# Attention and a routed feed-forward layer on one core: order of index, weight rounding and split, one-matmul range, last expert by halves

### Which function is being tuned?

```python
def balanced_assignment(scores):
    T, E = scores.shape
    C = T // E
    taken = jnp.zeros((T,), dtype=bool)
    parts = []
    for e in range(E):
        s = jnp.where(taken, -jnp.inf, scores[:, e])
        _, idx = jax.lax.top_k(s, C)
        parts.append(idx)
        taken = taken.at[idx].set(True)
    return jnp.concatenate(parts)
...
feat = x.reshape(-1, D)
norm = layer_norm(feat, ln_g, ln_b)
scores = norm @ centroids.T
sort_by_expert = balanced_assignment(scores)
routed = feat[sort_by_expert].reshape(E, C, D)
h = layer_norm(routed, ln_g, ln_b)
h = gelu(jnp.einsum('ecd,edf->ecf', h, w1) + b1[:, None, :])
h = jnp.einsum('ecf,efd->ecd', h, w2) + b2[:, None, :]
out = routed + h
# out goes back to the tokens' places, and x is added
```

### Which lines change?

`ahead` now has each INDEX right behind its RANK, LEAD falls from 17 to 13, and the SPLIT of expert 0 stands behind the next COUNT. ScalarE rounds w1 of experts 0 and 1 at the start, and that of expert e + 2 in the second half of expert e's DOWN pieces. GpSimd makes the low parts of expert 0 ahead of its loop, and those of expert e + 1 only when the SPLIT of expert e is done. The range of the scores is found with one matmul of all ones against a diagonal matrix in the place of a transpose and a broadcasting matmul, only expert 0's scores are scaled at once, and some small set-up moves into the attention. A Gelu without use is run ahead of the experts. The last expert's halves go to two PSUM banks, and each half has its own addition and scatter.

```diff
@@ -41,10 +41,10 @@
     HOT_PIECES = 2
     SPLIT_AT = 6
     COUNT_PARTS = 4
-    INDEX_AT = 2
-    LEAD = 17
+    LEAD = 13
     PASSES = {"GATHERED": 4.0, "UP": 6.0, "DOWN": 8.0}
     OWN_AFTER = {"COUNT": 13.0, "RANK": 25.0, "INDEX": 0.0}
+    EARLY_COUNT = 9.0
     GATHER_AT = 3
     XN_PIECES = 7
     POOL_ROOTS = NB - 5
@@
-        big2 = sb("big2", [1, 2])
+        big_diag = nT[:, 0, 0, :]
+        big2 = sb("big2", [P, 2])
@@ -267,14 +269,8 @@
         ahead = []
         for e in range(E):
             if e < E - 1:
-                for k in range(NPASS):
-                    ahead.append(("COUNT", e, k))
-                    if e >= 1 and k == INDEX_AT:
-                        ahead.append(("INDEX", e - 1, 0))
-            else:
-                ahead.append(("INDEX", e - 1, 0))
-            ahead.append(("RANK", e, 0))
-        ahead.append(("INDEX", E - 1, 0))
+                ahead += [("COUNT", e, k) for k in range(NPASS)]
+            ahead += [("RANK", e, 0), ("INDEX", e, 0)]
         own = [("GATHERED", 0, 0)]
         for e in range(E):
             own += [("UP", e, f) for f in range(FC)]
@@ -282,12 +278,12 @@
                 own.append(("DOWN", e, n))
                 if n == GATHER_AT and e + 1 < E:
                     own.append(("GATHERED", e + 1, 0))
-        expert_order, done, due, finished = [], 0, 0.0, []
+        expert_order, done, due, finished, split = [], 0, 0.0, [], []
         for n, step in enumerate(ahead):
-            expert_order += finished + [step]
-            finished = []
+            expert_order += finished + [step] + split
+            finished, split = [], []
             if n >= LEAD:
-                due += OWN_AFTER[step[0]]
+                due += EARLY_COUNT if step[0] == "COUNT" and step[1] == 1 else OWN_AFTER[step[0]]
             while done < len(own) and PASSES[own[done][0]] / 2 <= due:
                 piece = own[done]
                 due -= PASSES[piece[0]]
@@ -295,8 +291,11 @@
                 expert_order.append(piece)
                 if piece[0] == "DOWN" and piece[2] == FC - 1:
                     finished.append(("RES", piece[1], 0))
-                if piece[0] == "GATHERED" and piece[1] == 0 or piece[0] == "DOWN" and piece[2] == SPLIT_AT and piece[1] + 1 < E:
-                    expert_order.append(("SPLIT", piece[1] + (piece[0] == "DOWN"), 0))
+                if piece[0] == "GATHERED" and piece[1] == 0:
+                    split.append(("SPLIT", 0, 0))
+                    due = min(due, 0.0)
+                if piece[0] == "DOWN" and piece[2] == SPLIT_AT and piece[1] + 1 < E:
+                    expert_order.append(("SPLIT", piece[1] + 1, 0))
         for piece in own[done:]:
             expert_order.append(piece)
             if piece[0] == "DOWN" and piece[2] == 1:
@@ -526,12 +525,23 @@
             def scatter(e):
                 pool.wait_ge(res_ready, e + 1)
                 for h in range(2):
+                    if e == E - 1 and h == 1:
+                        pool.wait_ge(res_ready, E + 1)
                     pool.indirect_dma_start(out_f, bass.IndirectOffsetOnAxis(ap=idx[:, e % IS, h:h + 1], axis=0),
                                             res[:, e % 2, h, :], None).then_inc(out_done[e % 2], 16)
 
             for s in range(2):
                 pool.wait_ge(rows_out[s], 16 * (NB // 2))
             pool.wait_ge(b2_in, 16)
+            def split_w1(e):
+                for c in range(W1_PIECES):
+                    pool.wait_ge(w1_rounded, W1_PIECES * e + c + 1)
+                    if c == 0 and e >= 2:
+                        pool.wait_ge(up_full, FC * (e - 1))
+                    pool.tensor_tensor(w1_piece(w1_lo[e % 2], c), w1_piece(w1_sb[e % NW], c),
+                                       w1_piece(w1_hi[e % 2], c).bitcast(F32), ALU.subtract).then_inc(w1_split, 1)
+
+            split_w1(0)
             for e in range(E):
                 s = e % GR
                 pool.wait_ge(idx_ready, e + 1)
@@ -542,15 +552,12 @@
                                             bass.IndirectOffsetOnAxis(ap=idx[:, e % IS, h:h + 1], axis=0)).then_inc(got_in[s], 16)
                 if e >= 2:
                     scatter(e - 2)
-                for c in range(W1_PIECES):
-                    pool.wait_ge(w1_rounded, W1_PIECES * e + c + 1)
-                    if c == 0 and e >= 2:
-                        pool.wait_ge(up_full, FC * (e - 1))
-                    pool.tensor_tensor(w1_piece(w1_lo[e % 2], c), w1_piece(w1_sb[e % NW], c),
-                                       w1_piece(w1_hi[e % 2], c).bitcast(F32), ALU.subtract).then_inc(w1_split, 1)
                 pool.wait_ge(got_in[s], 32 * (e // GR + 1))
                 pool.tensor_tensor(got[s][:, :, D:], got[s][:, :, D:], b2_bc[:, e, :].unsqueeze(1).broadcast_to([P, 2, D]),
                                    ALU.add).then_inc(base_ready, 1)
+                if e + 1 < E:
+                    pool.wait_ge(hT_split, e + 1)
+                    split_w1(e + 1)
             for e in range(E - 2, E):
                 scatter(e)
             for s in range(2):
@@ -654,8 +661,10 @@
                 act.copy(w1_piece(w1_hi[e % 2], c), w1_piece(w1_sb[e % NW], c)).then_inc(w1_rounded, 1)
 
             act.wait_ge(st_full, NQ * NB)
-            for c in range(W1_PIECES):
-                round_w1(0, c)
+            for e in range(2):
+                for c in range(W1_PIECES):
+                    round_w1(e, c)
+            act.activation(warm[:, :], vec_cols[:, 0:1], ACT.Gelu_apprx_tanh)
             for what, e, f in expert_order:
                 if what == "INDEX":
 
@@ -679,8 +688,9 @@
                         act.wait_ge(down_full, e)
                     act.activation(hid[:, f, :], bank[4 + n % 2][:, 0:CAP], ACT.Gelu_apprx_tanh,
                                    bias=vec_cols[:, n:n + 1]).then_inc(gelu_done, 1)
-                    if e + 1 < E and f % 2 == 1:
-                        round_w1(e + 1, f // 2)
+                elif what == "DOWN" and f >= FC - W1_PIECES and e + 2 < E:
+
+                    round_w1(e + 2, f - (FC - W1_PIECES))
 
 
         @block.vector
@@ -778,6 +788,15 @@
                     dve.tensor_reduce(mx[:, i % 2, sub * HQ:(sub + 1) * HQ],
                                       s_bank[n % 2][:, :].rearrange("p (h k) -> p h k", h=HQ),
                                       AX.X, ALU.max).then_inc(max_done, 1)
+                elif what == "QUAD" and i == NB and sub == 0:
+
+                    dve.wait_ge(consts, 8)
+                    dve.wait_ge(max_done, NQ * NB)
+                    seq(dve.memset(scan[:, 0:1], FAR))
+                    seq(dve.memset(lim, 0.0))
+                    seq(dve.tensor_scalar(thr0[:, :], thr_iota[:, :], -HALF, None, ALU.add))
+                    seq(dve.tensor_scalar(thr[:, :], thr_iota[:, :], 0.5 / HALF, None, ALU.mult))
+                    seq(dve.tensor_copy(tok_f, tok_val[:, :]))
                 elif what == "MM":
                     dve.wait_ge(max_done, NQ * (i + 1))
                     seq(dve.tensor_scalar(mm[:, i % 2, 0, :], mx[:, i % 2, :], -1.0, None, ALU.mult))
@@ -845,31 +864,22 @@
 
 
             dve.wait_ge(free, frees["dve"])
-            dve.tensor_reduce(big1[:, :], sc[:, :, :].rearrange("p e b -> p (e b)"), AX.X, ALU.max,
-                              apply_absolute_value=True).then_inc(rt_dve, 1)
-            seq(dve.memset(scan[:, 0:1], FAR))
+            seq(dve.tensor_reduce(big1[:, :], sc[:, :, :].rearrange("p e b -> p (e b)"), AX.X, ALU.max,
+                                  apply_absolute_value=True))
+            seq.wait()
+            dve.tensor_scalar(big_diag, ident[:, :], big1[:, 0:1], None, ALU.mult).then_inc(rt_dve, 1)
             dve.wait_ge(rt_pe, 1)
-            seq(dve.memset(lim, 0.0))
-            seq(dve.tensor_reduce(big2[:, 0:1], count_bank[0:1, 0:P], AX.X, ALU.max))
+            seq(dve.tensor_reduce(big2[:, 0:1], count_bank[:, 0:P], AX.X, ALU.max))
             seq.wait()
             seq(dve.tensor_scalar(big2[:, 1:2].bitcast(U32), big2[:, 0:1].bitcast(U32), 0x7F800000, None, ALU.bitwise_and))
             seq.wait()
-            dve.tensor_scalar(big2[:, 0:1], big2[:, 1:2], 2.0, 2.0 ** -100, ALU.mult, ALU.max).then_inc(rt_dve, 1)
-            dve.wait_ge(rt_pe, 2)
-            seq(dve.tensor_copy(rng[:, :], count_bank[:, 0:1]))
+            seq(dve.tensor_scalar(rng[:, :], big2[:, 1:2], 2.0, 2.0 ** -100, ALU.mult, ALU.max))
             seq.wait()
 
             seq(dve.tensor_scalar(rng[:, :].bitcast(U32), rng[:, :].bitcast(U32), -1.0,
                                   float((254 + BITS - 1) << 23), ALU.mult, ALU.add))
             seq.wait()
-            seq(dve.tensor_scalar(sc[:, :, :].rearrange("p e b -> p (e b)"), sc[:, :, :].rearrange("p e b -> p (e b)"),
-                                  rng[:, 0:1], None, ALU.mult))
-            dve.wait_ge(consts, 8)
-            seq(dve.tensor_scalar(thr0[:, :], thr_iota[:, :], -HALF, None, ALU.add))
```

(28 more changed lines are left out.)

### Where does the old version spend its time?

How to read it: one execution, slowest core, us unless ns; L and a number is a source line. 1 busy time by engine, 2 the same in 40 slices (tenths; PEclk the granted TensorE clock), 3 DMA queues, 4 the chain that set the end, 5 groups by cost and what they waited for, 6 DMA issues and landing times.

```text
span 397.1 us, 7090 instructions
## 1 busy us (share of the span) xinstructions
PE 310.1 (78%) x2506; PEld 239.7 (60%) x2506; DVE 222.8 (56%) x827; ACT 159.0 (40%) x336; POOL 173.0 (44%) x274
## 2 busy tenths in 40 slices
PE   2695769798968896999955232899798979699992
PEld 2352446466746575677743121888687868699991
DVE  4144385459764565578494787476867585711100
ACT  3431514554544443466633001635343434255430
POOL 5340500312635376447563008073655454686511
PEclk9988977899998899599985555799998989879997
DMA  7679027912920059001114921027454443442000
GB/s 225 183 167 256 2 54 170 314 52 57 219 75 30 1 158 242 32 27 59 54 55 170 373 67 53 0 59 273 146 162 165 127 174 109 161 142 79 2 26 26
DMA packets 29498, 47.09 MB, mean 119 GB/s; under 512 B 3916, under 2 KB 17560, under 8 KB 29336
## 3 DMA queue, kind: packets, MB, share of 16 engines
q1 hardware_dynamic: 26768, 40.31, 34.5%
q0 software_dynamic: 2048, 6.29, 5.1%
q10 hardware_dynamic: 648, 0.05, 0.1%
HBM read 27.57 MB, written 6.29 MB: 85 GB/s over the span
## 4 chain that ended last, share of the span: by engine, by line
PE 30%; issue 13%; POOL 10%; DVE 8%; ACT 3%; DMA 2%; SPq 1%; DVEq 0%; POOLq 0%; ACTq 0%
PE bank L1178 7%; PE bank L1189 5%; POOL w_lo L549 4%; PE bank L1069 3%; PE bank L1114 2%; POOL out_dram L529 2%; PE bank L1054 2%; PE bank L1039 2%; POOL probs L541 1%; PE bank L1126 1%; DVE cmp L898 1%; PE bank L1120 1%; PE bank L1139 1%; DMA q_st<-hml 1%; PE bank L1100 1%
## 5 line engine op out<-in xcount | busy, mean ns | idle before, releaser
L1178 PE MATMUL bank<-hT_hl,w_hi 128*128 128x256 f32 x256 | 56.1, 318 | 2.8 <-DVE hT_hl L969 2.8
L778 DVE TENSOR_REDUCE mx<-bank 128x4 f32<-128x512 f32 x64 | 43.6, 684 | 24.1 <-PE bank L1039 23.9
L629 ACT ACTIVATE probs<-bank 128x512 f32<-128x512 f32 x64 | 38.2, 596 | 43.1 <-PE bank L1054 42.5
L496 POOL TENSOR_TENSOR hml<-rem,hml 128x512 bf16<-128x512 f32 x16 | 18.3, 1154 | 76.6 <-ACT hml L571 76.6
L680 ACT ACTIVATE rem<-bank,vec_cols 128x256 f32<-128x256 f32 x64 | 30.3, 474 | 43.5 <-PE bank L1178 43.5
L1178 PEld LDWEIGHTS bank<-hT_hl,w_hi 128*128 128x128 f32 x256 | 44.7, 215 | 3.9 <-DVE hT_hl L969 3.2
L1178 PE MATMUL bank<-hT_hl,w_lo 128*128 128x256 f32 x128 | 39.1, 305 | 0.0
L761 DVE SCALAR_TENSOR_TENSOR rem<-bank,qk_cols,hml 128x512 f32<-128x512 f32 x16 | 12.0, 750 | 46.3 <-ACT hml L616 26.9
L1189 PE MATMUL bank<-w_late,rem 128*128 128x256 f32 x160 | 37.8, 385 | 0.0
L541 POOL DMA_INDIRECT probs<-rows_d,idx x12 | 12.3, 1029 | 56.5 <-ACT idx L665 54.5
L1139 PE MATMUL bank<-cmp,ones_b 128*128 128x60 bf16 x196 | 15.7, 208 | 25.2 <-DVE cmp L895 12.8
(11 more groups left out here) (154 smaller groups left out, 678.8 us busy)
## 6 DMA issues: line engine op xcount, KB each, us to landing
w_late<-in_L_ffn_w_dram SPq DMA_DIRECT2D x10, 1024.0 KB, 7.5
k_st<-hml SPq DMA_DIRECT2D x24, 256.0 KB, 3.9
q_st<-hml SPq DMA_DIRECT2D x24, 256.0 KB, 5.6
w_own<-in_L_ffn_w_dram SPq DMA_DIRECT2D x6, 1024.0 KB
rows_d<-rows SPq DMA_DIRECT2D x16, 256.0 KB, 2.2
x_sb<-in_x_dram SPq DMA_DIRECT2D x4, 512.0 KB, 7.8
c_sb<-in_ctx_dram SPq DMA_DIRECT2D x4, 512.0 KB, 6.3
c_sb<-in_L_ffn_b_dram SPq DMA_DIRECT2D x1, 1024.0 KB, 5.0
```

The lines of the kernel that those rows point to most:

```text
L496: pool.tensor_tensor(hml[:, n, 2, c, :], rem[:, n, c, :], hml[:, n, 1, c, :], ALU.subtract).then_inc(l_ready, 1)
L629: act.activation(probs[:, n % 4, :], t_bank[n % 2][:, :], ACT.Exp, scale=SCALE).then_inc(exp_done, 1)
L778: dve.tensor_reduce(mx[:, i % 2, sub * HQ:(sub + 1) * HQ], s_bank[n % 2][:, :].rearrange("p (h k) -> p h k", h=HQ), AX.X, ALU.max).then_in ...
L1178: ins = pe.matmul(bank[4 + n % 2][:, 0:CAP], w1_hl[a][:, c, f * P:(f + 1) * P], hT_hl[:, b, c, :], start=(c == 0 and k == 0), stop=(c == K ...
```

### How long did it take before?

| | before |
| --- | --- |
| median of 3 runs | 396.58 us (395.18 to 399.21) |
| profiled execution, own time | 398.98 us |
| profiled execution, span | 397.1 us |
| granted TensorE clock, mean | 0.87 |
| PE busy | 310.1 us (78%) |
| DVE busy | 222.8 us (56%) |
| ACT busy | 159.0 us (40%) |
| POOL busy | 173.0 us (44%) |

### Did it help?

The edit saved 4.1% of the run time.

The changed kernel takes 381.59 us (median of 4 runs, 379.43 to 385.94); the kernel before, timed beside it, 397.32 us (395.18 to 399.21). The ratio is 0.959, with a 95% interval of 0.951 to 0.967. The execution that was profiled is the longest of the four, 385.94 us with a span of 384.2 us, and it counts as a slow one, which the ratio leaves out. Its attention part alone is 2.7 us longer than that of the kernel before; over all profiled executions of this document that part took 215.9 to 220.6 us. So stages are compared and not whole spans.

The account below looks back on a forecast made before the run. TensorE was taken as nearly full from the first expert's gather on, losing time in waits for short chains. Gains of 2, 4.5 and 1.5 us, together 8, plus 1 for rounding made 9 us: 387.5 us, range 381 to 394.

Parts of the forecast that it names:

- the start: Range to first split: index 0 skips the third count (2.7 us), rows used later, one range step less; 4.5 us gained.
- the end: After the last matmul: one scatter instead of two (0.96 us and 0.3 us issue) and half an addition less; 1.5 us gained.
- the middle: Between first and eighth split: 2 us gained from TensorE's waits and 1 us from the rounding.
- the rounding: Rounding of w1 no longer stands between the Gelus: 1 us gained.
- The main cause: VectorE's making of hT_hl falls from 3.24 us to 0.7 us everywhere with GpSimd's low parts behind it.
- 13 less 5 x 2.2, or 2 us gained: TensorE's waits over the experts: 13 us removed, less 2.2 us of new waits at each of five; 2 us gained.
- The 13 us: TensorE's removed waits: about 10 us for the comparison at four experts, some 3 us at the late last index.
- The 11 us: TensorE's new waits, 5 x 2.2 us: about 1.5 us for the gather and about 0.7 us for the split.
- The gather's term: Index matmuls to transposes take 7.2 us against 5.7 us of other TensorE work: 1.5 us wait at five or six experts.
- The other term: TensorE's remaining waits for the split, now 0.7 us: about 0.7 us each.
- The range itself: Range of the scores: one of two TensorE steps, 0.59 us, with its handovers about 1 us, falls away.
- The feared other side: Low parts stretch VectorE's one-hot pieces and result's addition by 2.5 us per expert; gathers late seven times, time 401 us.

### Why was the prediction right in direction and too small?

**The outcome.** 387.5 us was forecast, 9 us less than before, with a range of 381 to 394 us; measured were 381.59 us by the median and a ratio of 0.959, which is 380.2 us from the 396.58 us of before. The time lies at or just below the low end of the range. By stages, 4.5 us were forecast for the start, from the range of the scores to the first split, and 5.4 us were measured; for the end, behind the eighth split, it was 1.5 us and 1.5 us. For the middle, from the first to the eighth split, 3 us were forecast (2 for the waits and 1 for the rounding) and 8.6 us measured: the middle is where it failed.

**The main cause was named rightly.** The main cause of the gain is that VectorE's split of the gathered rows into a high and a low part (hT_hl) no longer runs at the same time as GpSimd's low parts of w1. The split was forecast to fall from 3.24 us to 0.7 us once GpSimd makes the low parts behind it. It takes 0.69 us eight times. With this part alone in the kernel before (low parts behind the split, fed by a rounding one expert ahead) the time fell to 0.974 of before (0.964 to 0.984), and the stretch from first to eighth split from 126.37 to 116.82 us, while the stage from the range to the first split and the end stayed the same to 0.01 us. With the low parts of six experts cut to 8 of 512 columns in the kernel before and nothing moved, the split of the third expert fell from 3.56 to 0.69 us, and the ratio was 0.973 (0.962 to 0.984). With them put back ahead of the split in the changed kernel the time was 407.76 us, 1.032 times the time before. So this part, with the rounding that feeds it, makes the larger share of the gain, 9.6 us of some 15.6 us.

**The step that failed: "13 less 5 x 2.2, or 2 us gained".** This sum set removed waits of TensorE, 13 us, against a new wait of 1.5 us for the gather and one of 0.7 us for the split at each of five experts, 11 us. Both terms were too large, the second by far: in the middle stage waits of 10.1 us became 3.7 us, 6.4 us gained.

The 13 us counted one wait twice: four waits of some 2.4 us for a comparison behind a long split, and 3 us at the last index because it stands late. Measured before were three such waits, 6.8 us, and one of 3.0 us at the last index but one, which is the wait behind the fourth long split: with the low parts cut to 8 columns and the index where it was, it fell to 0.4 us.

The 11 us measured 3.4 us for the gather over six experts, 1.2 us at most, and 0.3 us once for the comparison behind a split. The gather's term was mis-sized by two readings. From the start of the index matmuls to that of the transposes 7.24 us were read at one expert of the kernel before, and this was taken for all experts; in the changed kernel, where TensorE waited for the rows, it was 6.39 to 6.48 us at four experts, and 6.74 and 7.11 us at the two others. The gathers themselves take no less time than before: from issue to landing the median is 3.6 us before and 3.5 us after, from 3.3 to 4.4 us in both, and the expert that was read had one of the longer ones, 4.3 us. And TensorE's other work in this stretch was 5.9 us at five of the six experts, not 5.7 us. The other term was too large since the split, now 0.69 us, and the comparison were done, but for 0.3 us at one expert, when TensorE came to them.

**A term that was left out: the clock.** The sum priced waits only by their length. TensorE's busy time in the middle stage also fell, from 115.00 to 112.83 us, with about the same matmuls (843 and 853 groups) and a granted clock of 0.93 before and 0.97 after: the other 2.2 us of the 8.6 us. In the kernel before TensorE waited 1.97 us up to 303.79 us, and behind that its granted clock was 0.50 from 305 to 307 us, the lower of its two levels (1.2 and 2.4 GHz), with pairs of matmuls taking 0.63 us in the place of 0.40. It was 0.50 too behind the waits of 2.45 us, up to 323.9 us, and 2.98 us, up to 344.9 us. The kernel before, windows of the fourth to sixth expert (start and end; length; busy time and count of PE, PEld, DVE, ACT, POOL; granted clock, DMA share, GB/s):

```profile
304.00:324.14 20.14, 17.61 (x134) 15.66 (x131) 14.29 (x53) 7.85 (x17) 10.09 (x9) 0.92 0.44 154
324.14:346.13 21.99, 18.79 (x147) 16.59 (x146) 15.06 (x54) 7.89 (x18) 10.08 (x9) 0.90 0.48 162
346.13:362.84 16.71, 16.71 (x103) 15.68 (x103) 3.36 (x12) 7.92 (x18) 12.69 (x11) 0.82 0.42 135
```

The changed kernel has 1.00 in all three, and in these windows alone TensorE is busy 4.3 us less; part of that is lost again in the window of the first expert, where the clock is 0.85 in the place of 0.89. No run changed the clock by itself, so that the waits caused the falls is read from their order in the trace, and not shown alone. A wait of 2.41 us, up to 285.21 us, was followed by no fall: the granted clock stayed at 1.00.

**The start** was forecast at 4.5 us and gave 5.4 us (32.24 to 26.81 us from the range to the first split). The range itself gave 0.54 us in the place of the forecast 1 us: from its first step to the first comparison 3.20 us before and 2.66 us after, as the one matmul against the 128-column diagonal takes 0.81 us, more than the 0.59 us of the one taken away. The remaining 4.9 us are the earlier index and gather and the earlier use of the rows: with the old list put back into the changed kernel, and range, set-up and the Gelu run ahead kept, this stage took 31.75 us, 0.5 us less than before.

**The new list was right in its sign.** The new list puts each index right behind its ranks and uses the first gathered rows earlier. It was forecast to gain in the start and to cost waits for the gather in the middle. With the old list in the changed kernel the middle took 115.43 us and with the new one 117.76 us, so it costs 2.3 us there and gains 4.9 us ahead. But the 2.3 us are busy time of TensorE (109.85 against 112.83 us) and no waits (5.6 us idle with the old list, 4.9 us with the new one). By whole times the two kernels stand at 0.982 (0.976 to 0.988) and 0.959 (0.951 to 0.967) of the kernel before, further apart than the stages add up to, and they were not timed beside each other; what the list is worth between 2.6 and 9 us stays open.

**The rounding ahead was mis-sized.** It was put down as a help of 1 us. With the rounding left in its old place between the Gelus, and all the rest of the change, the kernel took 420.58 us (414.12 to 424.76) against 401.44 us (393.98 to 403.73) of the kernel before: GpSimd's next gather then stands behind low parts that wait for the last rounding, and TensorE waited 21 us for gathered rows.

**The end** was right: from the last split 22.25 us before and 20.73 us after, 1.5 us as forecast. With the low parts alone moved in the kernel before it was 22.24 us, so the two halves of the last expert make it. The timeline of the end after (all engines; L970 adds one half, L530 scatters it):

```profile
374.58 0.42 DVE L970 TENSOR_TENSOR res<-bank,probs 128x256 f32<-128x256 f32 x1 [8.92 <-PE bank L1209]
375.28 0.96 POOL L530 DMA_INDIRECT out_dram<-res,idx  x1 [7.09 <-DVE res L970]
377.94 0.42 DVE L970 TENSOR_TENSOR res<-bank,probs 128x256 f32<-128x256 f32 x1 [2.93 <-PE bank L1209]
378.63 0.96 POOL L530 DMA_INDIRECT out_dram<-res,idx  x1 [2.40 <-DVE res L970]
```

**The feared other side did not come.** The prediction named a slow-down to 401 us if the one-hot pieces and the result's addition on VectorE were stretched by GpSimd as the split had been. The addition is not: it takes 0.68 us in the middle of GpSimd's low parts, one of its inputs being in PSUM. The one-hot pieces can be, 1.67 us for 0.68 with the low parts moved but the old list kept; in the changed kernel they run when GpSimd is done, and take 0.68 to 0.69 us.

### What carries over to other kernels?

When one instruction of VectorE takes several times its usual time at some of its places, lay GpSimd's timeline beside it before anything else is blamed, and look at where each ends. Move GpSimd's bulk work behind the short step that TensorE waits for, and check what feeds that bulk work: it pulls everything that GpSimd does next with it. A chain's length is best read at several places, and at one where its receiver waits for it. Two waits that look like different causes can have one instruction behind them both. Where the granted clock fell behind a wait, removing the wait may be worth more than its length; here that was not shown alone.

### What did the runs show of the hardware?

VectorE's subtraction of two SBUF operands, 0.69 us alone, took 3.11 to 3.59 us when it met GpSimd's run of four subtractions and one addition, and up to 4.3 us with the low parts put back in the changed kernel. It did not end behind one instruction of GpSimd but behind the whole back-to-back run: 0.56 us after it in all four cases before, and 0.55 to 0.56 us after it in the five with the low parts put back. The Trainium skill ("SBUF — State Buffer", Who interferes with whom) has it that a VectorE instruction with two inputs in SBUF contends with GpSimd instructions that read SBUF, and one with at most one such input, outside the 2-port modes, does not; the traces agree on both, with 3.56 us for the split against 0.68 us for the addition that reads PSUM. The same section says that who issues first holds the shared ports for its whole instruction; here the wait went on past that: the split of 3.56 us spanned parts of two pieces and the addition behind them. A one-hot piece that came 0.16 us after the first of four GpSimd pieces, however, got in between the first and the second (1.67 us, and GpSimd's four pieces took 6.00 us in the place of 4.95 us). What decides between the two no run here settles.
